# Cross-attention with a ternary FFN: the first norm's scale folded into q, gain weights behind q, fp32 key tiles in the last units only

## The chip, the cores and the metric

The kernel runs on the 8 cores of one Trainium2 chip. Each core takes one of eight batches and holds all the weights; no core talks to another. A core has TensorE (PE, matmuls into PSUM banks), VectorE (DVE), ScalarE (ACT), GpSimd (POOL) and SyncE (SP, which issues most of the DMAs). Each engine works through its own queue in order and waits on semaphores. The metric is the device time of the slowest core, in microseconds. Cores 0 to 3 lie on one die, 4 to 7 on the other.

## The reference

```
x = x + attention(layernorm(x), ctx)        # x: 256 x 256 per batch, ctx: 1601 x 128
    q = rmsnorm(x Wq) * gq,  k = rmsnorm(ctx Wk) * gk,  v = ctx Wv      # 16 heads of 128, rms over each head
    softmax(q k^T / sqrt(128)) v, then Wo
x = x + ffn(layernorm(x))                   # 256 -> 1024 -> 256
    bitlinear: rms-normed rows rounded to 8-bit steps, weights rounded to -1, 0, 1
    silu, then gelu, then layer_norm, then the second bitlinear
layernorm: (x - mean) / sqrt(var + 1e-5);   rmsnorm: x * rsqrt(mean(x^2) + 1e-5) * g
```

Since q is divided by its own root mean square, a factor on its row, such as the first norm's 1/sqrt(var + eps), falls out, apart from what it does to the epsilon under the root.

## The kernel before

**Precision.** A product of two fp32 tiles is made from bf16 halves: hi x hi, hi x lo and lo x hi, three matmuls in one PSUM bank (`product`, L1112 to L1114). A hi half is the upper 16 bits or a rounded copy; a lo half is a subtraction on VectorE (`lower`, L669).

**The head.** x is normed (`x_normed`, L726 to L734), turned by TensorE (L1163) and split. q's first four heads are projected (L1151 to L1155), copied by ScalarE (qf, L442) and squared with sums (L470). Keys are only squared, for their norms: ctx times Wk into a bank, squares by ScalarE. The attention itself uses q carried through Wk (`through_wk`, qp), so that scores are qp times the turned context cT, which is split in three pieces (`cT_lower(0)` to `(2)`, casts at L676). q is normalised (`q_scales`, L762 and the root L700 to L708, then `normalise_first`, L781), turned (L1173), scaled by the gain column g_col and split (qT_hi on ScalarE, qT_lo L813 on VectorE), and carried through Wk (qp_hi, qp_lo). g_col and the guard of the exponential come from the two gain rows, which ScalarE's queue loads by DMA, spread over all partitions, once x has landed (L610, L611); `scales_and_guard` (L689 to L695) multiplies and reduces them.

The jobs of the head stand in a list, `BEFORE`: x, x, q, q, five keys, turn, key, wk, two keys. Each engine walks the list and does its own part of each job. VectorE does further work behind certain jobs: behind the second x `cT_lower(0)`, `wk_lower0` and `scales_and_guard`; behind the second q `q_scales(0)` and `normalise_first`; behind the second key `cT_lower(1)`; behind turn the first six steps of the keys' scales; behind wk the rest of them, `cT_lower(2)` and the first part of c_hi (L809).

POOL splits wq (L400), Wk turned (L405), multiplies q's second pair of heads (L415), splits context (L419) and another piece of Wk (L396), in this order.

**The loop.** 8 units (pairs of heads) of 13 key tiles. A step on TensorE: scores of the tile three steps ahead, jobs of the step (further q, keys, wvo, denominators, outputs), and the weighted sum of the tile, p times context. ScalarE makes the exponentials (L526, two of 256 columns a step, fp32), VectorE the lower half of p (p_lo, L669) and running sums (L845). For a few tiles per unit, `f32_tiles`, the weighted sum is one fp32 matmul (L1266) without p_lo.

**The tail.** For two row tiles of 128: norm, scale to 8 bits and round (`ffn_front`, L913 to L918, then L904 and L905, on VectorE), turn (L1276), up (L1283), bias, silu by tanh, gelu, layer norm (y, L970; its squares on ScalarE, L587), second quantisation in two parts (VectorE L904 and L905, ScalarE L594 and L596), turn (L1297), copy by ScalarE (L442), down (L1308), output (L995). `both(a, b)` interleaves the small steps of two tiles. `keep_busy(n, bank)` (L1314) issues n matmuls of 512 columns on zeros; BUSY gives the counts, ahead of the first turns and behind the up products.

## Time and profile before

| | |
|---|---|
| median of the runs shown | 274.61 us (lowest 273.96) |
| profiled execution | 274.69 us |
| its span on the slowest core, core 5 | 272.9 us |
| spans of the eight cores | 269.3 to 272.9 us |
| PE, DVE, ACT busy on core 5 | 87%, 83%, 79% |
| chain that ended last | PE 67%, DVE 13%, ACT 10%, DMA 6%, issue 4% |

The times of a profile count from the first instruction of a core. A row of a timeline gives start, duration, engine, line, operation, output and inputs, shapes, and in brackets how long the engine stood idle before it and what released it. In rows with x2 the duration holds both. Matmuls are pipelined, so a row's duration is longer than the step from one start to the next.

### The profile page before, as it was taken

How to read it: one execution, taken by the hardware profiler on the slowest of the kernel's cores; microseconds unless marked ns; L12 is line 12 of the kernel's file. 1: busy time of each engine (PE TensorE's matmuls, PEld its weight loads, DVE VectorE, ACT ScalarE, POOL GpSimd, SP SyncE). 2: the span in 40 equal slices, each digit the busy share in tenths (PEclk: the TensorE clock that was granted, in tenths of full speed). 3: DMA queues.
4: the chain of work that ended last, by engine and by line, in shares of the span. 5: the costliest groups of instructions: out<-in, count | busy, mean ns of one | idle time of the engine just before them, and what ended most of it. 6: DMA issues, size and time to landing. Idle time of an engine off the chain costs nothing.

```text
span 272.9 us, 4242 instructions; the slowest of 8 cores (269.3 to 272.9 us)
## 1 busy us (share of the span) xinstructions
PE 238.4 (87%) x1176; PEld 115.6 (42%) x1176; DVE 225.7 (83%) x513; ACT 215.1 (79%) x753; POOL 10.6 (4%) x21
## 2 busy tenths in 40 slices
PE   8847699999899999999899999999999999946044
PEld 2313244443455445444454445455555445412022
DVE  3547959999789767699698797899999989898984
ACT  1573799999968899899869968889799996617572
POOL 2210500000000000000000000000000000000200
PEclk9995999999999999999999999999999999997755
DMA  6899960000000000000000001920000000000001
GB/s 146 180 294 327 314 191 23 1 2 0 1 4 0 0 0 4 0 0 5 0 0 0 2 1 48 319 97 0 0 4 0 1 2 0 0 0 0 1 0 38
DMA packets 5892, 13.69 MB, mean 50 GB/s; under 512 B 429, under 2 KB 2926, under 8 KB 5358
## 3 DMA queue, kind: packets, MB, share of 16 engines
q1 hardware_dynamic: 5582, 13.31, 16.5%
q10 hardware_dynamic: 288, 0.13, 0.4%
q8 instruction: 9, 0.15, 0.2%
q14 instruction: 13, 0.11, 0.1%
HBM read 13.17 MB, written 0.26 MB: 49 GB/s over the span
## 4 chain that ended last, share of the span: by engine, by line
PE 67%; DVE 13%; ACT 10%; DMA 6%; issue 4%; DVEq 0%; ACTq 0%
PE bank L1112 19%; PE bank L1114 18%; PE bank L1113 18%; ACT squares_out L470 5%; DMA g_rows<-in_gk 4%; PE bank L1266 4%; ACT p_f L526 3%; PE bank L1192 2%; DMA x_res<-in_x 1%; DVE p_lo L669 1%; PE bank L1173 1%; DVE p_f L937 1%; PE bank L1152 1%; PE bank L1151 1%; PE bank L1155 1%
## 5 line engine op out<-in xcount | busy, mean ns | idle before, releaser
L526 ACT ACTIVATE p_f<-bank,guard,rk 128x256 f32<-128x256 f32 (+1 forms) x208 | 108.7, 598 | 18.8 <-PE bank L1114 17.7
L669 DVE TENSOR_TENSOR p_lo<-p_f 128x512 bf16<-128x512 f32 (+1 forms) x92 | 64.3, 699 | 18.1 <-ACT p_f L526 16.8
L470 ACT ACTIVATE squares_out<-bank 128x128 bf16<-128x128 f32 x224 | 60.9, 341 | 1.2 <-PE bank L1114 1.1
L845 DVE TENSOR_TENSOR acc<-acc,p_f 128x512 f32<-128x512 f32 (+1 forms) x88 | 60.0, 682 | 1.6 <-ACT p_f L526 0.7
L470 ACT ACTIVATION_READ_ACCUMULATOR squares_out<-bank 128x1 f32 x224 | 54.8, 274 | 0.0
L1114 PE MATMUL bank<-qp_hi,cT_lo 128*128 128x512 bf16 (+1 forms) x104 | 39.3, 378 | 0.0
L1113 PE MATMUL bank<-qp_lo,cT_hi 128*128 128x512 bf16 (+1 forms) x104 | 39.3, 378 | 0.0
L1112 PE MATMUL bank<-qp_hi,cT_hi 128*128 128x512 bf16 (+1 forms) x104 | 39.3, 377 | 0.0
L1112 PE MATMUL bank<-p_f,c_hi 128*128 128x512 bf16 (+1 forms) x92 | 35.7, 388 | 0.7 <-ACT o_f L442 0.5
L1114 PE MATMUL bank<-p_f,c_lo 128*128 128x512 bf16 (+1 forms) x92 | 35.6, 387 | 0.0
L1113 PE MATMUL bank<-p_lo,c_hi 128*128 128x512 bf16 (+1 forms) x92 | 34.7, 377 | 0.0
L1112 PE MATMUL bank<-wk_f,cT_hi 128*128 128x512 bf16 x52 | 20.7, 397 | 4.7 <-issue 2.5
L1114 PE MATMUL bank<-wk_f,cT_lo 128*128 128x512 bf16 x52 | 20.4, 392 | 0.0
L1113 PE MATMUL bank<-wk_lo,cT_hi 128*128 128x512 bf16 x52 | 20.0, 384 | 0.0
L1113 PEld LDWEIGHTS bank<-qp_lo,cT_hi 128*128 128x128 bf16 (+1 forms) x104 | 10.1, 97 | 15.6 <-issue 3.6
L1112 PEld LDWEIGHTS bank<-qp_hi,cT_hi 128*128 128x128 bf16 (+1 forms) x104 | 10.2, 98 | 13.8 <-issue 2.6
L1114 PEld LDWEIGHTS bank<-qp_hi,cT_lo 128*128 128x128 bf16 (+1 forms) x104 | 10.1, 97 | 12.3
L869 DVE SCALAR_TENSOR_TENSOR x_res<-bank,rec,x_res 128x256 f32<-128x256 f32 x32 | 13.9, 476 | 0.6 <-PE bank L1114 0.5
L1114 PEld LDWEIGHTS bank<-p_f,c_lo 128*128 128x128 bf16 (+1 forms) x92 | 8.8, 96 | 11.9
L1297 PE MATMUL bank<-identb,f_q 128*128 128x128 bf16 x16 | 2.0, 308 | 13.3 <-ACT f_q L596 12.2
L1112 PEld LDWEIGHTS bank<-p_f,c_hi 128*128 128x128 bf16 (+1 forms) x92 | 8.9, 97 | 9.9 <-ACT o_f L442 1.4
L1113 PEld LDWEIGHTS bank<-p_lo,c_hi 128*128 128x128 bf16 (+1 forms) x92 | 8.9, 97 | 9.0 <-issue 0.3
(190 smaller groups left out, 357.7 us busy)
## 6 DMA issues: line engine op xcount, KB each, us to landing
wq_all<-in_Wq SPq DMA_DIRECT2D x4, 512.0 KB, 13.5
wo_f<-in_Wo SPq DMA_DIRECT2D x1, 2048.0 KB, 17.0
wk_f<-in_Wk SPq DMA_DIRECT2D x4, 256.0 KB, 8.7
wvT<-in_WvT SPq DMA_DIRECT2D x1, 1024.0 KB, 11.3
wq_all<-in_w1T SPq DMA_DIRECT2D x1, 1024.0 KB, 7.2
wq_all<-in_w2T SPq DMA_DIRECT2D x1, 1024.0 KB, 10.2
ctx_f<-in_ctx SPq DMA_DIRECT2D x1, 768.0 KB
wkT_f<-in_WkT SPq DMA_DIRECT2D x1, 768.0 KB, 9.1
```

The costliest lines, as they stand in the source:

```text
L470: ins = act.activation(squares_out[:, n % 2, h], src[:, h], ACT.Square, accum_out=sums[:, j:j + 1])
L526: e = act.activation(p_f[0:rows, t, q], bank[0:rows, s, q], ACT.Exp, scale=rk[0:rows, g, at + j:at + j + 1], bias=guard[0:rows, 1:2])
L669: dve.tensor_tensor(dst, src, hi, ALU.subtract).then_inc(made, 1)
L845: dve.tensor_tensor(acc[0:rows, u % 2, :], a, p_f[0:rows, t, :], ALU.add).then_inc(added, 1)
L869: ins = dve.scalar_tensor_tensor(out=x_res[:, c % QT, :], in0=bank[:, bank_at(i), j * DIM:(j + 1) * DIM], scalar=rec[:, u % 2, c:c + 1], i ...
L937: dve.scalar_tensor_tensor(out=f_a[:, t, cols], in0=bank[:, UP_BANK[t][c], :], scalar=f_s1[:, t:t + 1], in1=b1_bc[:, cols], op0=ALU.mult, ...
L1112: pe.matmul(dst, a_hi, b_hi, start=start, stop=False)
L1113: pe.matmul(dst, a_hi, b_lo, start=False, stop=False)
L1114: return pe.matmul(dst, a_lo, b_hi, start=False, stop=stop)
L1151: pe.matmul(dst, xlnT_hi[:, k, rows], wq_hi[:, k, cols], start=(k == 0), stop=False)
L1192: last = pe.matmul(dst[:, a * DIM:(a + 1) * DIM], wvT[:, h * C:(h + 1) * C], wo_f[:, h, :], start=True, stop=True)
L1266: last = pe.matmul(dst, ctx_f[0:rows, t, :], p_f[0:rows, t, :], start=start, stop=stop)
```

## The change

The first norm only subtracts the mean; its variance, times EPS and the room of the root, goes as `ln_v` into the added term of q's root, one instruction for each of the two row tiles. `scales_and_guard` moves behind `normalise_first`. The third context piece (`cT_lower(2)`) moves ahead of the job wk. `f32_tiles` gives none in units 0 to 4 (before: one each in 0 to 3, two in 4), three in unit 5 (before two), two in 6 and 7 as before. In the tail the second row tile's first quantisation goes to ScalarE (`quantise_second`); two groups of dummy matmuls are new, 14 behind the semaphore of y of the first tile and 5 between the two tiles' turns; `ffn_scale2(1)` is interleaved with the end of `ffn_y(1)`, and the first output step comes behind it.

```
-    BUSY = (8, 8)
+    BUSY = (8, 8, 14, 5)
...
-        return (6,) if u < 4 else (4, 9)
+        return () if u < 5 else (3, 6, 9) if u == 5 else (4, 9)
...
+            def quantise_second():
+                act.wait_ge(x_scale_made, 1)
+                act.activation(xln[:, 1, :], xln[:, 1, :], ACT.Identity, scale=f_f1[:, 1:2], bias=round_up[:, 0:1]).then_inc(x_scaled, 1)
+                act.wait_ge(x_scaled, 1)
+                act.activation(f_q1[:, 1, :], xln[:, 1, :], ACT.Identity, bias=round_down[:, 0:1]).then_inc(f_q1_made[1], 1)
...
             act.activation(warm[:], guard[:, 1:2], ACT.Gelu)
+            quantise_second()
...
-                yield from link(dve.tensor_scalar(ln_v[:], ln_mv[:, :, 1], ROOT_ROOM, EPS * ROOT_ROOM, ALU.mult, ALU.add))
-                yield from rsqrt(ln_r[:], ln_v[:], ln_t[:])
                 for t in range(QT):
-                    dve.tensor_scalar(xln[:, t, :], x_res[:, t, :], ln_mv[:, t, 0:1], ln_r[:, t:t + 1],
-                                      ALU.subtract, ALU.mult).then_inc(xln_made, 1)
+                    dve.tensor_scalar(xln[:, t, :], x_res[:, t, :], ln_mv[:, t, 0:1], None, ALU.subtract).then_inc(xln_made, 1)
+                yield from link(dve.tensor_scalar(ln_v[:], ln_mv[:, :, 1], EPS * ROOT_ROOM, EPS * EPS * ROOT_ROOM, ALU.mult, ALU.add))
...
-                yield from link(dve.tensor_scalar(n2q[:, g, :], n2q[:, g, :], ROOT_ROOM / D, EPS * ROOT_ROOM, ALU.mult, ALU.add))
+                for t in range(QT):
+                    c = slice(4 * t, 4 * t + 4)
+                    ins = dve.tensor_scalar(n2q[:, g, c], n2q[:, g, c], ROOT_ROOM / D, ln_v[:, t:t + 1], ALU.mult, ALU.add)
+                yield from link(ins)
...
-                    whole(scales_and_guard())
                 elif JOBS[i] == ("q", QT - 1, 0):
                     whole(q_scales(0))
                     normalise_first()
+                    whole(scales_and_guard())
...
                         next(early)
+                    cT_lower(2)
                 elif JOBS[i] == ("wk", 0, 0):
                     whole(early)
-                    cT_lower(2)
...
-            whole(ffn_y(1))
+            last = ffn_y(1)
+            for _ in range(3):
+                next(last)
+            whole(both(last, ffn_scale2(1)))
             ffn_out(0)
-            whole(ffn_scale2(1))
...
             for t in range(QT):
+                if t == 0:
+                    pe.wait_ge(f_y_made[0], 1)
+                keep_busy(BUSY[2 + t], BUSY_BANK[1])
                 ffn_turn2(t)
```

VectorE's queue in the head, from the first piece of Wk on. Before, the gain rows (g_rows, guard, g_col) stand ahead of the first step of q's root (n2q):

```order
L669 TENSOR_TENSOR wk_lo<-wk_f 128x512
L689 TENSOR_TENSOR g_rows<-g_rows 128x128
L690 TENSOR_REDUCE guard<-g_rows 128x1
L691 TENSOR_TENSOR g_rows<-g_rows,ident 128x128
L692 TENSOR_REDUCE g_col<-g_rows 128x1
L694 TENSOR_SCALAR guard<-guard 128x1
L695 TENSOR_SCALAR guard<-guard 128x1
L762 TENSOR_SCALAR n2q<-n2q 128x8
```

After the change the same queue, from the last step of q's root on:

```order
L718 SCALAR_TENSOR_TENSOR rq<-nq,rq 128x8
L793 TENSOR_TENSOR qf<-qf,rq 128x2x256
L699 TENSOR_TENSOR g_rows<-g_rows 128x128
L700 TENSOR_REDUCE guard<-g_rows 128x1
L701 TENSOR_TENSOR g_rows<-g_rows,ident 128x128
L702 TENSOR_REDUCE g_col<-g_rows 128x1
L704 TENSOR_SCALAR guard<-guard 128x1
L705 TENSOR_SCALAR guard<-guard 128x1
L755 TENSOR_REDUCE n2k<-sq 128x4
L686 CAST cT_hi<-wT 128x384
```

The six steps of the gains moved behind the twelve of q's root and multiply, and ahead of the first key's sums and the second context piece.

VectorE's queue around qp_lo, the last input of the first scores (nk and rk are the keys' scales). Before:

```order
L704 SCALAR_TENSOR_TENSOR rk<-nk,rk 128x20
L669 TENSOR_TENSOR qp_lo<-bank,qp_hi 128x512
L705 TENSOR_TENSOR nk<-rk 128x20
L706 TENSOR_TENSOR nk<-nk,n2k 128x20
L707 SCALAR_TENSOR_TENSOR nk<-nk 128x20
L708 SCALAR_TENSOR_TENSOR rk<-nk,rk 128x20
L676 CAST cT_hi<-wT 128x640
L669 TENSOR_TENSOR cT_lo<-wT,cT_hi 128x640
L809 CAST c_hi<-ctx_f 128x768
```

After the change:

```order
L714 SCALAR_TENSOR_TENSOR rk<-nk,rk 128x20
L686 CAST cT_hi<-wT 128x640
L679 TENSOR_TENSOR cT_lo<-wT,cT_hi 128x640
L679 TENSOR_TENSOR qp_lo<-bank,qp_hi 128x512
L715 TENSOR_TENSOR nk<-rk 128x20
L716 TENSOR_TENSOR nk<-nk,n2k 128x20
L717 SCALAR_TENSOR_TENSOR nk<-nk 128x20
L718 SCALAR_TENSOR_TENSOR rk<-nk,rk 128x20
L821 CAST c_hi<-ctx_f 128x768
```

The cast and the lower half of the third context piece moved ahead of qp_lo and of the last four steps of the keys' scales.

TensorE's queue at the end, from the up products (wT,f_q1T) on; rows with zeros are dummies, L1297 the turns, L1308 the down products. Before:

```order
L1283 MATMUL bank<-wT,f_q1T 128x512 x8
L1314 MATMUL bank<-zeros,identb 128x512 x8
L1297 MATMUL bank<-identb,f_q 128x128 x8
L1308 MATMUL bank<-wT,wk_lo 128x256 x8
L1297 MATMUL bank<-identb,f_q 128x128 x8
L1308 MATMUL bank<-wT,wk_lo 128x256 x8
```

After the change:

```order
L1300 MATMUL bank<-wT,f_q1T 128x512 x8
L1331 MATMUL bank<-zeros,identb 128x512 x22
L1314 MATMUL bank<-identb,f_q 128x128 x8
L1325 MATMUL bank<-wT,wk_lo 128x256 x8
L1331 MATMUL bank<-zeros,identb 128x512 x5
L1314 MATMUL bank<-identb,f_q 128x128 x8
L1325 MATMUL bank<-wT,wk_lo 128x256 x8
```

Of the 22 dummies ahead of the first turn, 8 follow the up products as before and 14 wait for y; five stand between the two tiles.

## Rows read from the trace of the kernel before

**Rows 1.** Cores: span, mean granted TensorE clock.

```profile
core 1: 271.1 us, clock 0.960
...
core 5: 272.9 us, clock 0.949
```

**Rows 2.** Timeline of core 5's head, TensorE and ScalarE (start us, us, engine).

```profile
8.02 0.73 PE L1163 MATMUL bank<-ident,xln 128*128 128x128 f32 x4 [0.76 <-DVE xln L734]
...
11.24 0.60 ACT L442 ACTIVATE qf<-bank 128x512 f32<-128x512 f32 x1 [1.44 <-PE bank L1155]
...
14.12 0.27 ACT L470 ACTIVATION_READ_ACCUMULATOR squares_out<-bank 128x1 f32 x1
...
31.64 0.60 ACT L463 ACTIVATE sq<-bank 128x512 f32<-128x512 f32 x1 [1.74 <-PE bank L1114]
...
33.32 1.04 ACT L526 ACTIVATE p_f<-bank,guard,rk 128x256 f32<-128x256 f32 x2
```

**Rows 3.** Timeline of core 1's head.

```profile
11.11 0.39 PE L1151 MATMUL bank<-wq_all,xlnT_hi 128*128 128x512 bf16 x1 [1.88 <-DMA wq_all<-in_Wq]
...
13.71 0.60 ACT L442 ACTIVATE qf<-bank 128x512 f32<-128x512 f32 x1 [1.15 <-PE bank L1155]
...
15.72 0.29 DVE L689 TENSOR_TENSOR g_rows<-g_rows 128x128 f32<-128x128 f32 x1 [1.43 <-DMA g_rows<-in_gk]
...
22.75 0.74 DVE L813 SCALAR_TENSOR_TENSOR qT_lo<-bank,g_col,qT_hi 128x512 bf16<-128x512 f32 x1
...
31.50 1.04 ACT L526 ACTIVATE p_f<-bank,guard,rk 128x256 f32<-128x256 f32 x2
```

**Rows 4.** Timeline of core 5's head, VectorE.

```profile
16.73 1.06 DVE L689 TENSOR_TENSOR g_rows<-g_rows 128x128 f32<-128x128 f32 x1 [4.67 <-DMA g_rows<-in_gk]
...
19.03 0.16 DVE L762 TENSOR_SCALAR n2q<-n2q 128x8 f32<-128x8 f32 x1
...
21.84 0.68 DVE L747 TENSOR_REDUCE n2k<-sq 128x4 f32<-128x512 f32 x1
...
23.91 0.75 DVE L813 SCALAR_TENSOR_TENSOR qT_lo<-bank,g_col,qT_hi 128x512 bf16<-128x512 f32 x1
...
28.50 1.31 DVE L676 CAST cT_hi<-wT 128x640 bf16<-128x640 f32 x1 [0.21 <-DVE rk L708]
...
30.59 0.55 DVE L809 CAST c_hi<-ctx_f 128x768 bf16<-128x768 f32 x1
```

**Rows 5.** Timeline of core 6's head, ScalarE.

```profile
11.84 0.60 ACT L442 ACTIVATE qf<-bank 128x512 f32<-128x512 f32 x1 [1.49 <-PE bank L1155]
...
32.45 1.04 ACT L526 ACTIVATE p_f<-bank,guard,rk 128x256 f32<-128x256 f32 x2
```

**Rows 6.** Chain of waits, core 5, last unit (start us, us, what).

```profile
233.72 0.86 PE bank L1266 x2
234.58 0.23 PE bank L1112
```

**Rows 7.** Groups, core 5, 42 to 236 us (busy, mean ns | idle before).

```profile
L669 DVE TENSOR_TENSOR p_lo<-p_f 128x512 bf16<-128x512 f32 x80 | 55.0, 688 | 13.6 <-ACT p_f L526 12.7 <-DVE rk L708 0.4
```

**Rows 8.** Windows, core 5: stretch, busy PE, PEld, DVE, ACT, POOL, clock, DMA.

```profile
267.00:270.00 3.00, 2.65 (x16) 1.66 (x14) 1.82 (x11) 1.09 (x2) 0.00 (x0) 0.50 0.13 44
```

**Rows 9.** Timeline of core 5's tail.

```profile
255.86 1.28 DVE L970 SCALAR_TENSOR_TENSOR p_f<-p_f,f_z,wk_f 128x1024 f32<-128x1024 f32 x1
...
262.50 1.04 PE L1297 MATMUL bank<-identb,f_q 128*128 128x128 bf16 x8 [12.20 <-ACT f_q L596]
...
266.87 1.01 PE L1297 MATMUL bank<-identb,f_q 128*128 128x128 bf16 x8 [1.11 <-DVE f_q L905]
...
270.20 0.48 DVE L995 SCALAR_TENSOR_TENSOR xln<-bank,f_s,x_res 128x256 f32<-128x256 f32 x1 [1.07 <-PE bank L1308]
```

**Rows 10.** Timeline of core 3's tail.

```profile
264.30 0.61 PE L1297 MATMUL bank<-identb,f_q 128*128 128x128 bf16 x8 [1.11 <-DVE f_q L905]
...
266.61 0.48 DVE L995 SCALAR_TENSOR_TENSOR xln<-bank,f_s,x_res 128x256 f32<-128x256 f32 x1
```

14 lines of the change are left out of this document (9 added, 5 removed).

## The prediction

> **What bounds the kernel now.** I read the cores first: the run ends with its slowest core, core 5, at 272.9 us; core 1 ends at 271.1 [rows 1]. Then the head, core by core, because the first exponentials start at different times on different cores. On core 5 the second pair of exponentials starts at 33.32 [rows 2] and the core ends 239.6 us later; on core 1 it starts at 31.50 [rows 3] and the core ends 239.6 us later as well. So whatever the head of a core gains or loses arrives at its end unchanged: behind the head runs one long stretch with no DMA in its way, and there the chain of waits runs almost wholly over matmuls. The head is therefore where to look, and the slowest core's head sets the time.
>
> On core 5 the reader is to see this in the head [rows 4]: VectorE stands still for 4.67 us until the key gain (g_rows) has landed, because `scales_and_guard` stands ahead of q's root in its queue. Its block takes from 16.73 to 19.03 (2.30). Only then q's root and the first normalisation run, from 19.03 to 21.84 (2.81), though the last squares of q were read out by 14.39 [rows 2]. Behind them come a sum, the second context piece and another sum, 2.07 us, then qT_lo at 23.91.
>
> **The change, part by part.**
>
> *First norm.* Ten small VectorE steps leave the path of xln, about 2 us. But TensorE waits only 0.76 us for xln [rows 2], since its warm-up matmuls come before; so q comes at most 0.76 us earlier on core 5. Where q waits for something else it gains nothing: on core 1 the q matmul waits for its weights until 11.11, and q's copy stands at 13.71 [rows 3]. q's root gets two instructions in place of one: about +0.1.
>
> *Gains behind q.* The block of 2.30 now follows q's. On core 5: q's squares end at 14.39 - 0.76 = 13.6, q's block of 2.9 ends at 16.5, and the gain lands at 16.7 as before. So the gain block starts where it did, ends at 19.03, and with the 2.07 behind it qT_lo starts at 21.1 instead of 23.91: -2.8. On core 1 q's squares end 3.15 (core 5's 14.39 less 11.24, [rows 2]) behind 13.71, at 16.86; q's block ends at 19.8. The gain, which landed at 15.7, waits for it. Its block is 2.30, less what its first multiply took longer on core 5 (1.06) than on core 1 (0.29) [rows 4, 3]: 1.53, so 21.3, and qT_lo at 23.4, where it was 22.75: +0.65. This is the price of the new order where q is late: work that ran in a wait now stands behind it. Core 6 lies between: 11.84 [rows 5] + 3.15 + 2.9 = 17.9, + 1.53 + 2.07 = 21.5.
>
> *Third context piece before qp_lo.* In core 5 ScalarE sits idle for 1.74 us between the first exponentials and the next key's squares [rows 2], because that key's matmul wants this piece. Its cast starts at 28.50, behind the scales of the keys, and took 1.31; a wider cast next to it took 0.55 [rows 4]. Moved ahead, it runs while TensorE and ScalarE make qp, where VectorE idled; I price it at 0.55, the nearer shape with nothing on POOL, as POOL's next step waits for the scales behind it. Before, 9.41 us lay between qT_lo and the second exponentials (23.91 to 33.32). Without the 1.74, and with the way to the first exponentials as long as before, about 7.6 remain. At 1.31 it would be 8.4. The Trainium skill, "SBUF — State Buffer", section "Who interferes with whom", says that VectorE and GpSimd share a port pair as a lock: a cast can find it taken by a GpSimd operation and then waits for all of it. By this rule the cast at 28.50 was blocked by POOL's multiply and the moved one is not, so 7.6; by the old duration alone, 8.4.
>
> Sums for the second exponentials: core 5 21.1 + 7.6 = 28.7 (was 33.32, -4.6); core 6 29.1 (was 32.45, -3.3); core 1 31.0 (was 31.50, -0.5). Plus 239.6 each: 268.3, 268.7, 270.6. The slowest core changes: it is now the one whose q weights land late.
>
> *fp32 tiles.* Six go (units 0 to 3 one each, unit 4 two), one comes (unit 5). An fp32 product takes 0.86; three bf16 ones 3 x 0.23 = 0.69 [rows 6]. TensorE saves 5 x 0.17 = 0.85, and VectorE gets five more p_lo at 0.69. They hide in VectorE's idle time ahead of p_lo, 13.6 us over units 0 to 7 [rows 7]. I take -0.8. If the cover fails at some tiles, the gain is eaten: bounds -0.9 and +0.6 (one p_lo exposed, no gain).
>
> *Tail, second q1 on ScalarE.* VectorE loses two instructions from the interleaved front, ScalarE gets two ahead of its copies of q1T. A step earlier on one engine, a step later on the other: 0, bounds -0.3 and +0.3.
>
> *Tail, dummies.* On core 5 the last stretch ran at a granted clock of 0.50, the 1.2 GHz level, after TensorE had been idle for 12.2 us [rows 8, 9]. From the second turn's start to the last output step it took 266.87 to 270.20, 3.33 [rows 9]. On core 3 the same took 264.30 to 266.61, 2.31 [rows 10]; I take this as the 2.4 GHz level. Fourteen dummies from the moment y exists (about 257.2, when the step at 255.86 has ended, [rows 9]) take 14 x 512 columns at 1.2 GHz = 6.0 at most, until 263.2, and less if the clock rises among them; the turn they precede started at 262.50. With five more between the turns the clock should be up for the end: -1.02. Interleaving `ffn_scale2(1)` puts a small step ahead of the last quantisation, +0.1. I take -0.9; bounds -1.1 and +0.6 (dummies end late by 0.7 and the clock stays low).
>
> Loop and tail together -1.7 (0.8 + 0.9). **Sum:** slowest core 270.6 - 1.7 = 268.9, 4.0 below 272.9. The profiled execution took 274.69, 1.8 above its span and 0.1 above the median of the runs, 274.61. So 268.9 + 1.8 = 270.7.
>
> **The rivals.**
>
> 1. *No core's q is late.* The late weights of core 1 are one core in eight of one execution. Without them core 6 is the slowest: 268.7 - 1.7 + 1.8 = 268.8. For it: seven of eight cores. Against it: one of eight in the one execution seen, and the maximum over eight is what counts. Chance 0.25.
> 2. *The head gives almost nothing on the slowest core.* If q's weights land another microsecond later, q's root was already the late one before, and the gain block adds its full price behind it; or TensorE's new gap (an estimate from the sums above for core 5: from about 17, when q's turn is done behind its multiply, to about 20.5, one sum ahead of 21.1, when the second context piece is split) lets the clock fall and the first products are slow. Then only loop and tail remain: 274.7 - 1.7 = 273.0. Chance 0.15.
> 3. *The dummies hold the tail.* At 1.2 GHz throughout they end 0.7 late, push the copies of q2T and the squares of y, and the small step ahead of the last quantisation waits for those. Instead of -0.9 about +0.2: 271.8. Chance 0.10.
> 4. *Slower: VectorE becomes the bound in units 0 to 4.* Six more p_lo at 0.69 are 4.1 us. If VectorE has no idle time left there, TensorE waits for each. The fp32 saving is lost as well; with head (2.3) and tail (0.9) kept: 274.7 - 2.3 - 0.9 + 4.1 = 275.6. It decides if VectorE's idle time in each of these units is below 0.69. Against it: 13.6 us ahead of p_lo over eight units, most of it a wait for ScalarE. Chance 0.03.
>
> **The numbers.** The forecast has 0.47, the rivals 0.25, 0.15, 0.10, 0.03. Predicted is 270.7. The range goes to rival 1 with its tail bound at the low end (268.4) and to rival 2 at the high end (273.0). A difference of 2%, 5.5 us here, is about what a measurement of this kernel can tell from no change; faster by that means below 269.1. Rival 1 mostly lies there, and a little of the forecast where the head of the late core gains more: 0.23. Slower by it would be above 280.1, which none of these cases reaches, rival 4 included: 0.02 for what I do not see. Within: 0.75.
>
> **What would show it.** In the profile after: on a core with early q weights, qT_lo near 21, VectorE's wait for the gain short and no idle time of ScalarE before the first squares after the exponentials; second exponentials 3 to 4.6 us earlier; about 239.6 - 1.7 from there to the end. On a core whose q matmul waits for weights, the gain block right behind q's multiply and little gain. Granted clock 1.00 in the last 6 us, the last turn to the last output in about 2.3. Wrong would be: the head of the slowest core unmoved, VectorE gap-free in units 0 to 4 with TensorE waiting for p_lo, or the granted clock still 0.50 at the end.

## The result, and the profile after

The changed kernel takes 270.66 us (median of four runs, 270.38 to 271.38) against 274.46 for the kernel before on the same chip. The ratio is 0.985, 95% interval 0.981 to 0.988: faster by 1.5%, clear of no change, but less than the 2% that the prediction counted as a difference. One of the four runs before took 307.72 us, in the chip's slower state; it lies in the median of 274.46 but not in the ratio, so the two medians divided give 0.986. The profiled execution took 271.38 us, with a span of 269.5 on its slowest core, 3; before it was 274.69 and 272.9 on core 5 [rows 1].

The cores' list of the changed kernel (span, mean granted TensorE clock) shows which core ends last:

```profile
core 1: 268.4 us, clock 0.959
...
core 3: 269.5 us, clock 0.959
core 4: 268.5 us, clock 0.966
core 5: 266.9 us, clock 0.972
```

Cores 3 and 4 are those whose q matmuls waited for their weights (2.72 and 1.93 us). Here is core 3's head in the timeline (start us, us, engine, what; in brackets the idle time before and what ended it), a row for each step of the prediction:

```profile
10.39 0.39 PE L1168 MATMUL bank<-wq_all,xlnT_hi 128*128 128x512 bf16 x1 [2.72 <-DMA wq_all<-in_Wq]
...
12.35 1.03 PE L1172 MATMUL bank<-wq_lo,xlnT_hi 128*128 128x512 bf16 x2 [0.90 <-POOL wq_lo L401]
...
17.49 0.36 DVE L773 TENSOR_SCALAR n2q<-n2q,ln_v 128x4 f32<-128x4 f32 x2 [3.91 <-ACT squares_out L471]
...
20.50 0.29 DVE L699 TENSOR_TENSOR g_rows<-g_rows 128x128 f32<-128x128 f32 x1
...
24.08 0.74 DVE L825 SCALAR_TENSOR_TENSOR qT_lo<-bank,g_col,qT_hi 128x512 bf16<-128x512 f32 x1
...
32.49 1.07 ACT L527 ACTIVATE p_f<-bank,guard,rk 128x256 f32<-128x256 f32 x2
```

TensorE waits 2.72 us for q's weights, then for GpSimd's low part of them. VectorE waits 3.91 us for q's squares, and the gain block stands behind q's instead of in that wait. The second exponentials start at 32.49; the slowest core before had them at 33.32 [rows 2]. So from the slowest core before to the slowest core after the head gained 0.83 us and no more.

What the eight cores did in the two profiled executions, in three stages that add up to the end of the last output step:

| stage (us; range, mean) | before | after |
|---|---|---|
| start to second exponentials | 30.9 to 33.3, 31.87 | 28.8 to 32.5, 30.46 |
| from there to the last value-output product | 205.33 to 205.41, 205.37 | 204.56 to 204.75, 204.65 |
| from there to the last output step | 30.35 to 31.66, 31.27 | 29.53 to 29.98, 29.70 |

On the slowest cores, core 5 before and core 3 after: -0.83, -0.66 and -1.92 (31.47 to 29.55) make -3.41, the 272.9 less 269.5. The gain is therefore mostly loop and tail, where the prediction had seen the larger part in the head.

The timeline of core 3's end:

```profile
254.94 4.61 PE L1331 MATMUL bank<-zeros,identb 128*128 128x512 bf16 x14 [6.37 <-DVEq L986]
...
260.19 0.62 PE L1314 MATMUL bank<-identb,f_q 128*128 128x128 bf16 x8 [0.64 <-ACT f_q L605]
...
262.24 1.24 PE L1331 MATMUL bank<-zeros,identb 128*128 128x512 bf16 x5
...
264.55 0.61 PE L1314 MATMUL bank<-identb,f_q 128*128 128x128 bf16 x8 [1.07 <-DVE f_q L917]
...
266.79 0.48 DVE L1010 SCALAR_TENSOR_TENSOR xln<-bank,f_s,x_res 128x256 f32<-128x256 f32 x1 [0.21 <-PE bank L1325]
```

The fourteen idle matmuls end 0.64 us ahead of the first turn. The turns take 0.62 and 0.61 (before 1.04 and 1.01 [rows 9]), and the last turn to the last output step takes 2.24 (before 3.33 [rows 9]). Windows of the same core (stretch; busy time and count of PE, PEld, DVE, ACT, POOL; granted clock) show the clock:

```profile
254.90:260.00 5.10, 4.61 (x14) 1.62 (x14) 4.66 (x22) 3.41 (x4) 0.00 (x0) 0.71 0.00 0
260.00:263.30 3.30, 2.55 (x21) 1.59 (x21) 2.98 (x6) 2.29 (x6) 0.00 (x0) 1.00 0.02 5
263.30:266.80 3.50, 1.82 (x17) 1.11 (x16) 2.98 (x13) 2.38 (x4) 0.00 (x0) 1.00 0.00 0
```

It rose to 1.00, the 2.4 GHz level, among the idle matmuls and stayed there to the end, where it was 0.50 before [rows 8].

### The profile page after: what moved, and what is told of

Read it like the earlier page. It is cut to its first block, busy times and chain, and to the rows that moved or that the text cites. A ratio compares the mean times of both kernels' runs of the same rounds, so it can differ in the third digit from the quotient of the medians.

```text
span 269.5 us, 4297 instructions; the slowest of 8 cores (266.1 to 269.5 us)
## 1 busy us (share of the span) xinstructions
PE 241.9 (90%) x1200; PEld 116.6 (43%) x1200; DVE 224.9 (83%) x511; ACT 216.7 (80%) x755; POOL 11.0 (4%) x21
## 4 chain that ended last, share of the span: by engine, by line
PE 57%; DVE 16%; ACT 14%; issue 7%; DMA 3%; POOL 1%; DVEq 0%; SPq 0%; ACTq 0%; POOLq 0%
PE bank L1129 17%; PE bank L1131 16%; PE bank L1130 16%; ACT squares_out L471 8%; ACT p_f L527 4%; DMA wq_all<-in_Wq 3%; DVE acc L857 3%; PE bank L1283 2%; DVE p_lo L679 2%; PE bank L1172 1%; PE bank L1209 1%; DVE p_f L959 1%; PE bank L1169 1%; PE bank L1168 1%; DVE p_f L985 1%
## 5 line engine op out<-in xcount | busy, mean ns | idle before, releaser
L679 DVE TENSOR_TENSOR p_lo<-p_f 128x512 bf16<-128x512 f32 (+1 forms) x97 | 67.2, 695 | 16.9 <-ACT p_f L527 15.3
L1129 PE MATMUL bank<-p_f,c_hi 128*128 128x512 bf16 (+1 forms) x97 | 37.6, 388 | 0.7 <-ACT o_f L443 0.5
L1131 PE MATMUL bank<-p_f,c_lo 128*128 128x512 bf16 (+1 forms) x97 | 37.6, 387 | 0.0
L1130 PE MATMUL bank<-p_lo,c_hi 128*128 128x512 bf16 (+1 forms) x97 | 36.6, 377 | 0.0
L1331 PE MATMUL bank<-zeros,identb 128*128 128x512 bf16 x35 | 10.5, 458 | 6.4 <-DVEq L986 6.4
L1129 PEld LDWEIGHTS bank<-p_f,c_hi 128*128 128x128 bf16 (+1 forms) x97 | 9.4, 97 | 10.4 <-ACT o_f L443 1.4
```

Of the source, the lines that this page charges most:

```text
L679: dve.tensor_tensor(dst, src, hi, ALU.subtract).then_inc(made, 1)
L1129: pe.matmul(dst, a_hi, b_hi, start=start, stop=False)
L1130: pe.matmul(dst, a_hi, b_lo, start=False, stop=False)
L1131: return pe.matmul(dst, a_lo, b_hi, start=False, stop=stop)
L1331: pe.matmul(bank[:, b, :], identb[:], zeros[:], start=True, stop=True)
```

## The experiments

Each kernel is the changed one with the edit shown. Times are ratios to the kernel before, run on the same chip, with 95% intervals; the change itself stands at 0.985 (0.981 to 0.988). These intervals are about 1 us wide to each side, so the verdicts on single parts come from the stages in the traces, where all eight cores agree far better.

**The fp32 tiles.**

```
-        return () if u < 5 else (3, 6, 9) if u == 5 else (4, 9)
+        return (6,) if u < 4 else (4, 9)
```

> The changed kernel with the old list of fp32 key tiles (one in each of units 0 to 3, two in each of units 4 to 7: five more than in the change). Between the second exponentials and the last value-output matmul the change's cores take 204.56 to 204.75 us, those before 205.32 to 205.41. Theory: the whole of that difference is the five tiles, so this kernel goes back to 205.3 to 205.4 there, and its time is 0.7 us above the change's, about 271.4 us or a ratio to the kernel before of 0.988. Rival (VectorE, which gets five more subtractions of 0.69 us in units 0 to 4 by the change, took part of the gain, and the rest of it is due to something in the head): the stage goes back by more than 0.71 us or by less than 0.4, the time with it.

Measured: ratio 0.989 (0.984 to 0.993). Second exponentials to the last value-output product: 205.19 to 205.32 on the eight cores, mean 205.28, against 204.65. With the rest of the change in place the tiles are worth 0.63 us, as the theory has it. But VectorE takes back half of what they bring. Counted from the second exponentials on, the exponentials of the changed kernel come 0.17 to 0.20 us further ahead of this kernel's at each of the six tiles that went, and fall back by 0.41 at one step of unit 1 and by 0.20 at one of unit 5 (medians of the cores).

**The idle matmuls of the tail.**

```
-    BUSY = (8, 8, 14, 5)
+    BUSY = (8, 8)
...
-                if t == 0:
-                    pe.wait_ge(f_y_made[0], 1)
-                keep_busy(BUSY[2 + t], BUSY_BANK[1])
```

> The changed kernel without the idle matmuls ahead of the second layer's turns (14 and 5) and without the wait of TensorE ahead of them; the order of the scales in the tail stays that of the change. Theory: the end (last turn to last output) goes back from 2.23 to 3.33 us on most cores, since turns take 1.0 instead of 0.62 and down products 1.87 instead of 1.03 at half clock; the first turn's products are at half clock as well, but wait for the first quantisation either way, and the stage between the two turns stays near 4.36. So the time is 1.1 us above the change's, about 271.8 us, ratio 0.989. Rival (the end was shortened by the new order of the last scales, not by the clock): the end stays near 2.3 us and the time at 270.7, ratio 0.985.

Measured: ratio 0.990 (0.984 to 0.995). Core 4, the slowest, in the timeline:

```profile
259.97 1.03 PE L1314 MATMUL bank<-identb,f_q 128*128 128x128 bf16 x8 [13.29 <-ACT f_q L605]
...
264.33 1.01 PE L1314 MATMUL bank<-identb,f_q 128*128 128x128 bf16 x8 [1.11 <-DVE f_q L917]
...
267.60 0.48 DVE L1010 SCALAR_TENSOR_TENSOR xln<-bank,f_s,x_res 128x256 f32<-128x256 f32 x1 [1.24 <-PE bank L1325]
```

Last turn to last output step is 3.27 us again, 3.26 or 3.27 on all eight cores. So the idle matmuls bring the 1.03 us at the end, and the new order of the last scales, which this kernel keeps, only 0.07 (3.33 to 3.26). They also have a price. In the changed kernel ScalarE's last step ahead of the first turn is 0.05 to 0.06 us old when the turn starts on five cores, and 0.10 to 0.15 on cores 0, 2 and 7, where the idle matmuls end only then. In later runs with the same tail they hold the first turn by up to 0.7 us on some cores. The second turn then follows up to 0.43 sooner (3.93 instead of 4.36), so some 0.3 of that reaches the end.

**The second quantisation of q1, back on VectorE.**

```
-            quantise_second()
...
-                if t:
-                    dve.sem_inc(x_scale_made, 1)
-                else:
-                    for ins in quantise(...):
+                for ins in quantise(...):
```

> The changed kernel with the second tile's first quantisation back on VectorE. In the change the first turn comes 5.24 us after the last value-output matmul, before it 5.50. Theory: those 0.26 us are the two VectorE instructions that ran between the first tile's (0.34 each), so this kernel's first turn comes 5.50 us behind the last value-output matmul again, and the time is 0.3 us above the change's, about 270.9 to 271.0 us, ratio 0.986. Rival 1 (the prediction's own price, nothing, as ScalarE's copy of the second tile waits as long as it gained): no difference in the up products' start. Rival 2 (the wvo-to-turn stage became 0.56 us shorter in the mean, and all of it is this edit): 271.2 us, ratio 0.988.

Measured: ratio 0.986 (0.981 to 0.991). The first turn comes 5.50 us behind the last value-output product on every core, as before the change, and 5.24 in the changed kernel. The up products start 6.26 behind it instead of 6.02. The theory holds up to this point, and the prediction's price of nothing was off by 0.24 us. The rest of this kernel's tail can't be compared core by core, as on seven cores the idle matmuls hold its first second-layer turn by 0.3 to 0.7 us.

**The whole old head.** Three edits in one, each shown in full with its own run below:

```
+                yield from rsqrt(ln_r[:], ln_v[:], ln_t[:])
...
                     wk_lower0()
+                    whole(scales_and_guard())
...
                     whole(early)
+                    cT_lower(2)
```

> The changed kernel with the whole head of the kernel before: first norm with its root ahead of the centred tiles, gains ahead of q's scales, third context piece behind the early key scales. The fp32 tiles, ScalarE's quantisation and the idle matmuls of the tail stay. Theory: the second exponentials start as before (30.9 to 33.3 us over the cores, mean 31.9) instead of 28.8 to 32.5 (mean 30.5), and the time is the change's plus what the slowest core lost: 33.3 less 32.5 is 0.8 us by the two profiled executions, 1.4 us by the means, so 271.5 to 272.1 us, ratio 0.989 to 0.991. Rival (on the core whose q weights land late the gains ahead of q are hidden anyway, so the new head gives nothing where it counts): 270.7 us, ratio 0.985.

Measured: ratio 0.988 (0.984 to 0.993). The second exponentials start at 30.4 to 32.7, mean 32.07, as before the change (31.87). So the new head is worth about 1.4 to 1.6 us to the mean core at that point. On the slowest core it is 0.2 (32.67 against 32.49), and the interval of the ratio takes in 0.985, so the rival, that the new head gives nothing where it counts, isn't excluded. But this kernel's next stage is shorter, 204.17 instead of 204.65, on every core: something in the new head costs 0.5 us later. The experiment with the root first shows what.

**Gains ahead of q's scales.**

```
                     wk_lower0()
+                    whole(scales_and_guard())
                 elif JOBS[i] == ("q", QT - 1, 0):
                     whole(q_scales(0))
                     normalise_first()
-                    whole(scales_and_guard())
```

> The changed kernel with one thing of the head undone: the gain block (product, two reductions, guard) stands ahead of q's scales again, where it waits for the gain rows. In the change's profiled execution the three cores whose q weights land late (1, 3, 4) start q's scales at 16.2 to 17.5 us and do the gains behind them in 1.53; the other five start at 14.0 to 14.6. Theory 1 (the order trades one kind of core against the other): where the q weights land late, the gain block now lies in VectorE's idle time ahead of q's sums and qT_lo comes up to 1.5 us earlier (22.6 instead of 24.1 on a core like 3); where the gain rows land last (15 to 16.7 us), q's scales wait for them and for 1.5 to 2.3 us of block, and qT_lo comes 0.5 to 2 us later. The slowest core changes its kind and the time stays within 0.7 us of the change's ratio of 0.985. Theory 2 (the prediction's: the order is worth about 2.3 us on the slowest core): 272.5 to 273 us against 274.5 of before, ratio 0.993.

Measured: ratio 0.987 (0.978 to 0.995). Theory 1 holds. Two cores in the timeline, first core 1, whose gain rows came early, then core 4, whose rows came late:

```profile
13.98 0.51 DVE L699 TENSOR_TENSOR g_rows<-g_rows 128x128 f32<-128x128 f32 x1 [3.06 <-DMA g_rows<-in_gk]
...
15.74 0.35 DVE L773 TENSOR_SCALAR n2q<-n2q,ln_v 128x4 f32<-128x4 f32 x2
...
20.79 0.74 DVE L825 SCALAR_TENSOR_TENSOR qT_lo<-bank,g_col,qT_hi 128x512 bf16<-128x512 f32 x1
```

```profile
17.40 0.29 DVE L699 TENSOR_TENSOR g_rows<-g_rows 128x128 f32<-128x128 f32 x1 [4.19 <-DMA g_rows<-in_gk]
...
19.67 0.35 DVE L773 TENSOR_SCALAR n2q<-n2q,ln_v 128x4 f32<-128x4 f32 x2
...
24.74 0.75 DVE L825 SCALAR_TENSOR_TENSOR qT_lo<-bank,g_col,qT_hi 128x512 bf16<-128x512 f32 x1
```

From q's scales to qT_lo it is 5.05 us with the gains first, and 6.6 on core 3 of the change: the sums and the second context piece then lie in the time that TensorE's turn and ScalarE's copy take anyway. In exchange q's scales start at 15.7 to 19.7 instead of 14.0 to 17.5. qT_lo comes at 20.8 to 24.7, mean 22.32; in the change at 21.4 to 24.1, mean 22.48; before at 21.5 to 23.9, mean 22.58. The new order moved the wait from one kind of core to the other and bought nothing that these runs can show. The time decides little here: its interval takes in 0.993, Theory 2's value, as well as 0.985.

**The third context piece, late.**

```
                         next(early)
-                    cT_lower(2)
                 elif JOBS[i] == ("wk", 0, 0):
                     whole(early)
+                    cT_lower(2)
                     c_upper(0, C_CUT)
```

> The changed kernel with the third context piece (a cast and a subtraction on VectorE, 0.48 and 0.82 us in the change) back behind the early key scales. Theory: key jobs 6 and 7 on TensorE, which need the piece, wait for it again, qT_lo to second exponentials goes from 7.2 to 8.6 us back to 9.4, and the time rises by 0.8 to 1.0 us, ratio 0.988 to 0.989. Rival (VectorE's backlog of the first unit decides, not the place of the piece; in the run with the whole old head the stage from second exponentials to the last value-output matmul was 0.5 us shorter than in the change): at most half of that is left at the end, ratio 0.986 to 0.987.

Measured: ratio 0.991 (0.987 to 0.994). qT_lo to second exponentials takes 9.17 to 9.43 us, mean 9.39, against 7.98 in the change and 9.30 before. The next stage stays at 204.56, so nothing of it is given back and the rival falls. VectorE on core 1:

```profile
25.72 1.31 DVE L686 CAST cT_hi<-wT 128x640 bf16<-128x640 f32 x1 [0.21 <-DVE rk L718]
...
27.81 0.55 DVE L821 CAST c_hi<-ctx_f 128x768 bf16<-128x768 f32 x1
```

The late cast takes 1.31 again and the wider one behind it 0.55. So the moved piece is what the head gained: 1.4 us in the mean, the whole difference of the mean heads.

**More idle matmuls in the head's gap.**

```
-    IDLE_WORK = {("q", 0, 0): 2, ("turn", 0, 0): 3, ("scores", 0, 0): 1}
+    IDLE_WORK = {("q", 0, 0): 2, ("turn", 0, 0): 8, ("k", 5, 0): 8, ("scores", 0, 0): 1}
...
                 if kind == "k":
+                    idle_work(JOBS[i], dst)
```

> The changed kernel with more idle matmuls on TensorE in the stretch in which it waits for q and for the second context piece: eight instead of three ahead of the first turn of q, and eight new ones between that turn and key job 5. In the change the matmuls of key job 5 and of the products behind it took 0.63 us (half clock) instead of 0.38 for some 2 to 5 us, and qT_lo to second exponentials took 8.25 to 8.6 us on five cores and 7.2 to 7.3 on three. Theory (the gap costs the clock, and that cost 1.2 us on the slowest cores): key job 5 at 0.38 us, qT_lo to second exponentials 7.2 to 7.4 us on all cores, time 1.0 to 1.2 us below the change's, ratio 0.981. Rival 1 (the clock isn't what the idle matmuls decide): the same products at 0.63, ratio 0.985. Rival 2 (at half clock the idle matmuls themselves reach into key job 5, up to 1.5 us): ratio 0.987 or more.

Measured: ratio 0.982 (0.977 to 0.987), profiled execution 268.64 us. The theory holds in the trace. First core 5 of the changed kernel: TensorE between q's turn and the exponentials.

```profile
18.21 0.66 PE L1190 MATMUL bank<-ident,qf 128*128 128x128 f32 x4 [1.74 <-DVE qf L793]
...
21.25 0.59 PE L1129 MATMUL bank<-wk_f,cT_hi 128*128 128x512 bf16 x1 [2.38 <-issue]
...
25.05 0.63 PE L1129 MATMUL bank<-wk_f,cT_hi 128*128 128x512 bf16 x1
```

and its windows over the gap and behind it, columns as above:

```profile
18.90:21.20 2.30, 0.00 (x0) 0.00 (x0) 2.07 (x7) 0.69 (x1) 0.00 (x0) 0.75 1.02 385
21.20:24.00 2.80, 2.75 (x10) 1.37 (x11) 2.59 (x10) 1.14 (x8) 0.00 (x0) 0.50 1.01 309
24.00:26.50 2.50, 2.50 (x7) 0.89 (x6) 2.04 (x6) 1.19 (x2) 0.23 (x1) 0.50 1.06 321
```

Then core 5 of this kernel, timeline and windows:

```profile
18.64 0.66 PE L1191 MATMUL bank<-ident,qf 128*128 128x128 f32 x4 [0.50 <-DVE qf L793]
...
19.13 1.89 PE L1145 MATMUL bank<-zeros 128*128 128x512 bf16 x8
...
21.63 0.40 PE L1129 MATMUL bank<-wk_f,cT_hi 128*128 128x512 bf16 x1 [0.61 <-DVE cT_lo L679]
```

```profile
18.90:21.20 2.30, 2.12 (x12) 0.91 (x10) 2.05 (x8) 0.78 (x2) 0.00 (x0) 1.00 1.01 244
21.20:24.00 2.80, 1.96 (x12) 1.02 (x13) 2.63 (x10) 1.39 (x9) 0.00 (x0) 1.00 0.95 204
```

In the changed kernel the granted clock fell while TensorE stood still for 2.38 us and was at 0.50, the 1.2 GHz level, for the next 5; products that take 0.39 us at 1.00 took 0.63 there. With the gap filled it stays at 1.00, and qT_lo to second exponentials takes 7.13 to 7.16 us on all eight cores, where the change had 7.16 to 8.61. So 0.8 us of the moved piece was lost to the clock in the mean, up to 1.5 on a core. The gap alone doesn't set the loss: cores 2 and 7 have the same 2.38 us, but their clock was back at 1.00 sooner, and they took 7.33 and 7.18. Nor is the loss new: the kernel before had 0.50 there too (core 5 from 21 to 26 us, after TensorE stood still for 5.46 ahead of q's turn). Only its core 1 kept 1.00 from qT_lo on:

```profile
22.70:27.00 4.30, 3.53 (x19) 1.39 (x16) 3.40 (x14) 3.59 (x19) 0.40 (x1) 1.00 0.95 300
27.00:31.50 4.50, 2.55 (x12) 1.19 (x13) 4.47 (x5) 2.41 (x12) 2.74 (x3) 1.00 0.99 340
```

It took 8.75 us from qT_lo to the second exponentials, where the other seven took 9.16 to 9.43. At a held clock the moved piece is therefore worth about 1.6 us (8.75 less 7.14).

**Pieces ahead of q's scales, and q's high parts first.**

```
                 elif JOBS[i] == ("q", QT - 1, 0):
+                    cT_lower(1)
+                    cT_lower(2)
                     whole(q_scales(0))
...
-    BEFORE = [...] + [("k", t, g) for t, g in k_all[:5]]
+    BEFORE = [...] + [("k", t, g) for t, g in k_all[:6]]
...
+                    for r in (range(QT) if g == 0 and t == 0 else (t,) if g else ()):
                         for k in range(KC):
                             pe.matmul(..., xlnT_hi[...], wq_hi[:, k, cols], ...)
```

The two old calls of `cT_lower` go. The last edit puts the high-part products of both q tiles ahead of the first low part.

> A version of the change for the core whose q weights land late: both later context pieces go ahead of q's scales on VectorE (which waits there 2 to 5 us for q's sums), key job 5 goes ahead of the first turn of q, key job 6 ahead of the products with the turned key weights, and TensorE does the high parts of both q tiles before the low parts, for which it waits on GpSimd (0.9 us of matmuls that now run in that wait). Theory: on a late core q's sums come 0.9 us earlier, and between the gain block and qT_lo 0.91 us (second piece) goes away, so qT_lo comes at 22.2 instead of 24.1 and the second exponentials 1.8 to 2.5 us earlier; on the early cores the pieces only move (the second piece's data land at 12 to 14 us, about when q's sums are there). Time 1.5 to 2 us below the change's, ratio 0.978 to 0.980. Rival (on early cores the pieces hold up q's scales by 2.2 us and they become the slowest): ratio 0.985 to 0.988.

Measured: ratio 0.988 (0.983 to 0.994). A miss, and the rival's way. On core 3 q's sums did come sooner: the last of the eight squares was read out 3.79 us behind the first low part (13.22 to 17.01), where the change took 5.11. But VectorE, with the two pieces now ahead of q's scales, reached them only at 18.28. ScalarE and VectorE on core 3:

```profile
16.74 0.27 ACT L471 ACTIVATION_READ_ACCUMULATOR squares_out<-bank 128x1 f32 x1
...
16.15 1.35 DVE L686 CAST cT_hi<-wT 128x640 bf16<-128x640 f32 x1
17.54 0.83 DVE L679 TENSOR_TENSOR cT_lo<-wT,cT_hi 128x640 bf16<-128x640 f32 x1
18.28 0.35 DVE L773 TENSOR_SCALAR n2q<-n2q,ln_v 128x4 f32<-128x4 f32 x2
```

On five cores (0, 3, 4, 6 and 7) the pieces held q's scales up like this, by 0.6 to 1.7 us. On cores 3 and 5 q's scales to second exponentials took 12.2 us; on four cores it was 14 and more, with 8.2 to 8.4 behind qT_lo instead of 6.5 (granted clock 0.50 on core 0 from 22.4 to 27.5 us, 1.00 on core 5). That q's weights came at 8.9 to 11.3 in this execution (8.6 to 10.4 in the change's) covers some of the miss, and how much isn't separated.

**The first norm as before.**

```
+                yield from rsqrt(ln_r[:], ln_v[:], ln_t[:])
                 for t in range(QT):
-                    dve.tensor_scalar(xln[:, t, :], x_res[:, t, :], ln_mv[:, t, 0:1], None, ALU.subtract).then_inc(xln_made, 1)
+                    dve.tensor_scalar(xln[:, t, :], x_res[:, t, :], ln_mv[:, t, 0:1], ln_r[:, t:t + 1],
+                                      ALU.subtract, ALU.mult).then_inc(xln_made, 1)
```

with the constant epsilon and one instruction instead of two in q's scales.

> The changed kernel with the first norm as before: the root of the variance (ten small VectorE instructions) ahead of the two centred tiles, which are scaled by it, and a constant in q's epsilon. Theory (the prediction's): the centred tiles are ready some 2 us later, but TensorE's first turns wait for the end of the warm-up matmuls in the change (6.8 to 7.6 us), so they start 0 to 0.8 us later, about 7.3 to 8.0 as in the kernel before; q's scales lose one instruction of 0.36 us. On a core whose q weights land late nothing is left of it. Time 0 to 0.5 us above the change's, ratio 0.985 to 0.987. Rival (the 2 us reach the end): ratio 0.992.

Measured: ratio 0.983 (0.979 to 0.988), not slower than the change. The first turn of x starts at 6.9 to 7.6 us instead of 6.0 to 7.6, and the first q matmul at 9.46 in the mean instead of 9.35. And the stage from the second exponentials to the last value-output product takes 204.22 to 204.33 us on the eight cores instead of 204.56 to 204.75. So the change's first norm costs 0.40 us in the loop. Up to q's first matmul it brings 0.1 between these two executions, less than their scatter (means of 8.88 to 10.06 in other runs with the same norm). The loop's 0.40 accounts for most of the old head's 0.5 as well. What TensorE waits for in the loop on core 5 (engine, line, what it waited for: us, times, longest), in the change and then in this kernel:

```profile
PE bank L1129 <- DVE wvo_lo L679: 1.3, 1, 1.3
...
PE bank L1129 <- DVE p_lo L679: 0.2, 1, 0.2
```

```profile
PE bank L1128 <- DVE wvo_lo L679: 1.1, 1, 1.1
```

The two rows differ by 0.4 together: VectorE hands over later. The two instructions of 0.22 each that the scales of every later quartet (four heads) now have, where one of 0.17 stood, are the one thing that the change's norm puts into the loop. VectorE at the first later quartet on core 2, in the change and then in this kernel:

```profile
51.32 0.36 DVE L773 TENSOR_SCALAR n2q<-n2q,ln_v 128x4 f32<-128x4 f32 x2
51.71 0.17 DVE L710 TENSOR_SCALAR nq<-n2q 128x8 int32<-128x8 int32 x1
```

```profile
53.20 0.16 DVE L773 TENSOR_SCALAR n2q<-n2q 128x8 f32<-128x8 f32 x1
53.39 0.17 DVE L710 TENSOR_SCALAR nq<-n2q 128x8 int32<-128x8 int32 x1
```

The next step comes 0.39 us behind the first instead of 0.19. Counted from the second exponentials on, the change's exponentials fall behind this kernel's in two steps of 0.18 to 0.20, at 35 and at 146 us, on every core. Ahead of both, VectorE runs with no wait on another engine from a quartet's scales (22.7 and 136.7 us) to the wait's tile, so it carries the 0.2 along; behind the second later quartet no step follows. Place and size fit on all eight cores; no run changed that instruction alone.

**Gain rows loaded at once.** Gains first, eleven idle matmuls ahead of q's turn and three ahead of key job 5, and

```
-            act.wait_ge(ld["x"], 16)
             act.dma_start(g_rows[:, 0, :], gq.partition_broadcast(P)).then_inc(ld["g"], 16)
```

> The gain block ahead of q's scales, as in the run with the gains first, but ScalarE issues the two loads of the gain rows at once instead of behind the landing of x; eleven idle matmuls ahead of the first turn of q and three ahead of key job 5, so that TensorE's clock holds. With the gains first, q's scales to second exponentials took 12.2 us at full clock and 12.9 at half, against 14.4 to 16.1 in the change, but q's scales waited for the gain rows, which landed at 13.6 to 17.4 us. Theory: the rows land some 3 us earlier, the block lies in VectorE's idle time on every core, q's scales start with q's sums (14 to 17.5 us), and 12.2 us later come the second exponentials: 26.5 to 29.7 us instead of 28.8 to 32.5, time 2 to 2.8 us below the change's, ratio 0.975 to 0.978. Rival 1 (the early gain rows hold up x or the q weights by as much as they gain): ratio 0.985. Rival 2 (VectorE's backlog in the first unit takes it back, as it took 0.5 us between the old head and the new): ratio 0.980.

Measured: ratio 0.994 (0.991 to 0.997), slower than the change. Rival 1, far beyond its size. TensorE on core 6:

```profile
8.37 0.68 PE L1180 MATMUL bank<-ident,xln 128*128 128x128 f32 x4 [2.08 <-DVE xln L741]
...
16.04 0.59 PE L1168 MATMUL bank<-wq_all,xlnT_hi 128*128 128x512 bf16 x1 [6.56 <-DMA wq_all<-in_Wq]
```

Over the cores q's first matmul starts at 10.0 to 16.0, mean 12.57, where it was 9.35. Behind q's sums all went as expected (12.2 to 13.0 us to the second exponentials): the price is in the loads alone.

**The same, with the squares first.** ScalarE squares both q tiles ahead of the copies; TensorE does the high parts first.

```
                 if kind == "q":
+                    if g:
                         copy(qf[:, t, :], src).then_inc(q_copied, 1)
...
+                if job == ("q", QT - 1, 0):
+                    for r in range(QT):
+                        copy(qf[:, r, :], bank[...], ...).then_inc(q_copied, 1)
```

> The kernel of the run with the early gain rows, and the q sums made sooner: TensorE does the high parts of both q tiles ahead of the low parts, and ScalarE squares both q tiles ahead of the two copies (0.5 us each) that q's scales don't need; eight idle matmuls ahead of the turn. In the change q's sums come 5.1 us behind the first low part, of which 0.6 is that part, 3 are two copies and eight squares on ScalarE, and TensorE's second tile lies inside. Theory: q's scales start 1.0 us earlier than in the run with the early gain rows, the time follows by 0.8 to 1.0 us, ratio 0.972 to 0.975. Rival (the copies, now behind the squares, hold up the squares of the first keys, and the early key scales, not q, set the first exponentials): no gain over that run, ratio 0.976 to 0.978.

Measured: ratio 0.993 (0.990 to 0.996), the same as the run above. Within the head it does what it should: from q's first matmul to q's scales 5.84 us in the mean (12.48 to 18.32) instead of 6.39 (12.57 to 18.96), while the way from there to the second exponentials grows from 12.54 to 12.83. The late weights, 9.9 to 15.3 us, hide it.

**The gain rows in line.** Gap filled, gains behind q, and the gain loads moved from ScalarE's queue to SyncE's, behind the second context load:

```
             sp.dma_start(cT_f[:, b:SK], ctxT[:, b:]).then_inc(ld_cT[1], 16)
+            sp.dma_start(g_rows[:, 0, :], gq.partition_broadcast(P)).then_inc(ld["g"], 16)
+            sp.dma_start(g_rows[:, 1, :], gk.partition_broadcast(P)).then_inc(ld["g"], 16)
```

> The kernel of the run with the gap filled (eight idle matmuls ahead of the first turn of q, eight ahead of key job 5), and the two loads of the gain rows issued by SyncE, in line behind the second context load, instead of by ScalarE on a queue of their own. With these loads ahead of everything on ScalarE's queue the q weights landed at 10.0 to 16.0 us instead of 8.6 to 10.4, so small packets of another queue hold up the q weights; in the change they are issued at 3.3 to 4.7 us, while the q weights are still under way. Theory: in line behind the second context load they can't hold the q weights up, which then land by 9 us on every core; the gain rows land at 13 to 16 us, ahead of the gain block at 16 to 18; the late cores' second exponentials come some 1 us earlier than with the gap filled alone, ratio 0.977 to 0.980. Rival 1 (the q weights are late on some cores for another reason): ratio 0.981 to 0.983, as with the gap filled alone. Rival 2 (the rows land behind 18 us, or the turned key weights, now behind them, hold up the products with them): 0.984 or more.

Measured: ratio 0.983 (0.981 to 0.986). Rival 1: q's first matmul starts at 8.1 to 11.0, mean 9.35 as in the change, and two cores are still late. So in the changed kernel it is not the gain rows that make q's weights late on some cores. What does is open; which cores are late differs from one execution to the next.

The two versions with the gap filled, 0.982 and 0.983, stand below the change's 0.985 by 0.5 to 0.8 us, but the intervals overlap, and the run with the root first has 0.983 without the filled gap. Their traces show the cause of a gain (7.14 us behind qT_lo on every core); their times don't prove it.

## Why the prediction came out right, and where it was wrong

The time was forecast at 270.7 and came at 270.66, and that close it came by luck. For the slowest core the forecast had the second exponentials at 31.0 and 237.9 us from there to the end; the profiled execution had 32.49 and 237.0, 1.5 too late and 0.9 too short. The 0.6 that is left is made good because the profiled execution, at 271.38, was 0.7 slower than the median.

- **The head arrives at the end unchanged.** Held: behind the second exponentials all cores agree within 0.2 us up to the last value-output product. But "unchanged" was about one kernel; the new first norm made that stage 0.4 us longer (the run with the root first), which reading it as constant could not show.
- **Slowest core is one with late weights.** Held: core 3 waited 2.72 us for them [core 1 before: rows 3]. q's scales started there at 17.49, forecast 16.86 from a core that was less late.
- **First norm.** At most 0.76 us of gain, none where weights are late: 0.1 in the mean, which the scatter covers. The 0.1 for the second instruction in q's scales was priced for the first quartet alone. That step missed the three later quartets; two of them are late by 0.19 us each, 0.4 in the loop.
- **Gains behind q.** The block sizes held on the late core: 2.4 to q's product plus 0.6, 1.53 for the gain, 2.05 for the sums and the piece; from q's scales to qT_lo 6.59, forecast 6.5. On five cores q's own block took 3.7 to 3.9 us instead of 2.9 (why stands in the last section). But the claim that the order gains 2.8 us where the gain rows are late failed as an account of the change: with the gains first and all else as in the change, qT_lo comes at the same mean time, 22.3 against 22.5, and the time can't tell the two orders apart.
- **Third context piece.** The cast shrank from 1.31 to 0.48 (forecast 0.55), and the 7.6 us lay within what came, 7.16 to 8.61; on core 3 it was 8.41. The miss is in the clock. Rival 2 named it (a gap of TensorE from about 17 to 20.5 that lets the clock fall) and gave it a chance of its own, but the forecast's sum had no term for it. It cost 0.8 us in the mean and 1.27 on core 3 (8.41 less 7.14). The piece itself is worth about 1.6 us at a held clock (8.75 on core 1 before, less 7.14), near the 1.74 of the forecast; with the piece late the clock had fallen too, so 9.39 less 7.14 would count both.
- **fp32 tiles.** Forecast -0.8, measured -0.63 with the new first norm and -1.1 to -1.2 with the old (205.37 to 204.25 in the run with the root first, to 204.17 with the old head). Each of the six tiles brings 0.17 to 0.20, as priced, but the cover that the prediction named, VectorE's idle time, isn't whole: 0.41 in unit 1 and 0.20 in unit 5 come back, and 0.4 of that is the norm's instruction. With the old tiles this instruction costs nothing (205.28 against 205.37 before), so the two parts of the change draw on the same idle time, which the prediction priced for each alone.
- **Second q1 on ScalarE.** Forecast 0, measured -0.24: ScalarE's quantisation runs beside VectorE's, so the first tile no longer waits for the second one's instruction.
- **Idle matmuls in the tail.** Forecast -0.9 with the new order of the scales counted at +0.1; measured -1.10 at the end, the order being worth -0.07. On core 3 they ended 0.64 us ahead of the turn; on three other cores they ended with it, and in other runs they held it, so rival 3 came on some cores in a small way, up to some 0.3 us at the end. On core 3 the stage from the last value-output product to the end gained 1.92, of which these 1.03 and the 0.24 above are accounted for. Most of the rest, 0.58, lies between the first up product and the first second-layer turn (17.51 to 16.93). It goes with the eight up products, which the change doesn't touch (3.53 us on core 5 before, 1.90 to 3.45 on the cores after); that they cause it isn't shown. In other runs with the change's whole tail that stage takes 29.5 to 30.4 us, so the 29.55 of the profiled core 3 lies at the low end.
- **Rival 4**, VectorE as the bound in the first units, came in miniature: 0.6 us (0.41 and 0.20) instead of 4.

So of the change's parts the runs show: moved context piece -1.4 us in the mean (with the clock's loss in it), idle matmuls -1.0, tiles -0.6, q1 on ScalarE -0.24, order of the gains nothing that can be told from 0, first norm -0.1 in the head, within the scatter, and +0.4 in the loop.

## What to carry to other kernels

Price an instruction that a change puts into a repeated stage in every repetition, and against the idle time that another part of the same change uses up: the second instruction of q's scales cost 0.4 us in the loop, and only because the fp32 tiles had gone. A reordering that helps the core with late data of one kind hurts the core with late data of another; judge it by the mean and the latest core over several executions, not by the one core that was slowest once. And where TensorE has a gap, read the granted clock behind it: a gap of 2.38 us cost up to 1.5 us in slower products, and thirteen more idle matmuls gave it back.

## What the runs showed of the hardware

**VectorE and GpSimd.** Which instruction of VectorE runs beside GpSimd's subtraction changes with the schedule; on the five cores with the longer q block one of them is stretched. Core 5 of the changed kernel, VectorE's and GpSimd's timeline:

```profile
15.98 1.04 POOL L406 TENSOR_TENSOR wkT_lo<-wkT_f 128x512 bf16<-128x512 f32 x1 [5.58 <-DMA wkT_f<-in_WkT]
...
16.09 0.95 DVE L717 SCALAR_TENSOR_TENSOR nq<-nq 128x8 f32<-128x8 f32 x1
...
26.27 1.04 POOL L416 TENSOR_TENSOR qf<-qf,rq 128x512 f32<-128x512 f32 x1 [9.25 <-DVEq L784]
...
26.68 1.05 DVE L821 CAST c_hi<-ctx_f 128x768 bf16<-128x768 f32 x1 [0.55 <-DVE rk L718]
```

A step of 128x8 elements takes 0.17 us elsewhere in the same block and 0.95 here, until GpSimd's ends at 17.02. The cast that took 0.55 before [rows 4] takes 1.05, and the third piece's cast, now with GpSimd still, 0.48. The Trainium skill, "SBUF — State Buffer", section "Who interferes with whom", has this as an exclusive lock on a shared port pair, taken for a whole instruction; the rows agree. This is where the 0.8 us of q's block on five cores went, since it now runs when the turned key weights land; on the three late cores GpSimd is done before q's block starts, and it took 3.0.

**Small loads ahead of a large one.** Two loads of 64 KB, spread to all partitions in 512-byte rows, issued 3 us earlier on another engine's queue, delayed q's first matmul, which waits for 512 KB of weights, by 3.2 us in the mean. On core 6 TensorE also waited 2.08 us for the centred x. The Trainium skill, "DMA: Bandwidth & Descriptors", section "Queues, rings and completion order", says that each DMA engine goes round its queues packet by packet, so a second queue takes its turns from the first. The run agrees in direction; that the rows' size is why it costs so much isn't shown here.
